# A transformer block with a routed feed-forward: router weights held in the array, transposes behind a dense block, low halves one by one, output stores on another queue

**Profile.** The page is one execution under the profiler, slowest core; times in us unless marked ns, Lnnn a source line. Parts: engine busy times, 40 slices in busy tenths (PEclk is TensorE's granted clock), DMA queues, the critical chain, the costliest instruction groups (busy, mean ns, idle before and its releaser), DMA issues. The chain is left out here.

```text
span 1699.1 us, 24557 instructions
## 1 busy us (share of the span) xinstructions
PE 1649.5 (97%) x8005; PEld 986.1 (58%) x8005; DVE 953.3 (56%) x1422; ACT 716.3 (42%) x817; POOL 869.1 (51%) x394
## 2 busy tenths in 40 slices
PE   8999999999999999999999999999988799999998
PEld 6788888876454554555545555555434577445443
DVE  4534444447777777777777777777788645000010
ACT  4221112222565556555655655555663321222222
POOL 3020000022988889888988898889896333000030
PEclk9999999999999999999999999999999899999999
DMA  7475566565237333324232423332900335557742
GB/s 266 154 244 203 187 203 207 185 185 163 67 99 269 91 92 85 96 71 109 67 96 76 109 62 96 88 97 62 320 26 0 125 124 198 173 180 254 272 150 74
DMA packets 126138, 238.88 MB, mean 141 GB/s; under 512 B 11056, under 2 KB 43824, under 8 KB 118272
## 3 DMA queue, kind: packets, MB, share of 16 engines
q1 hardware_dynamic: 63248, 159.78, 31.8%
q10 hardware_dynamic: 59904, 68.69, 11.6%
q0 software_dynamic: 2928, 9.64, 1.7%
HBM read 152.08 MB, written 85.98 MB: 140 GB/s over the span
## 5 line engine op out<-in xcount | busy, mean ns | idle before, releaser
L824 POOL TENSOR_TENSOR pool_sum<-pool_sum,prob 128x1024 f32<-128x1024 f32 x304 | 729.3, 2399 | 59.0 <-ACT prob L860 34.4
L1017 DVE TENSOR_REDUCE mx<-psum 128x1 f32<-128x512 f32 x968 | 606.3, 684 | 187.1 <-PE psum L916 185.4
L860 ACT ACTIVATE prob<-psum 128x1024 f32<-128x1024 f32 x512 | 505.4, 1023 | 344.9 <-PE psum L945 332.0
L916 PE MATMUL psum<-ks,qmax 96*128 96x512 f32 x968 | 372.2, 430 | 0.3
L928 PE MATMUL psum<-prob,vh 128*32 128x512 f32 x2048 | 336.1, 600 | 0.1
L928 PE MATMUL psum<-prob,ones 128*32 128x512 f32 x704 | 333.3, 599 | 0.0
L945 PE MATMUL psum<-qexp,ks 98*128 98x512 f32 x1024 | 325.0, 400 | 8.4 <-ACT prob L860 8.4
L916 PEld LDWEIGHTS psum<-ks,qmax 96*128 96x128 f32 x968 | 181.4, 187 | 204.7 <-issue 120.9
L945 PEld LDWEIGHTS psum<-qexp,ks 98*128 98x128 f32 x1024 | 185.2, 189 | 52.8 <-ACT prob L860 19.1
L928 PEld LDWEIGHTS psum<-prob,vh 128*32 128x32 f32 x2048 | 75.8, 109 | 176.1 <-issue 123.2
L471 POOL TENSOR_TENSOR AL<-q_raw,AH 128x2048 fp32r<-128x2048 f32 x1 | 4.6, 4607 | 255.5 <-ACT AH L534 255.5
(11 more groups left out here) (210 smaller groups left out, 1628.8 us busy)
## 6 DMA issues: line engine op xcount, KB each, us to landing
ks<-kh_scratch SPq DMA_DIRECT2D x120, 256.0 KB, 4.0
kh_scratch<-khi ACTq DMA_DIRECT2D x16, 1024.0 KB, 4.3
kl_scratch<-klo ACTq DMA_DIRECT2D x16, 1024.0 KB, 6.3
v_scratch<-vsb ACTq DMA_DIRECT2D x16, 1024.0 KB, 5.1
vh<-v_scratch SPq DMA_DIRECT2D x16, 1024.0 KB, 4.9
ring<-w1T_dram SPq DMA_DIRECT2D x16, 1024.0 KB, 6.2
ring<-w2T_dram SPq DMA_DIRECT2D x16, 1024.0 KB, 9.9
craw<-ctxT_dram SPq DMA_DIRECT2D x15, 1024.0 KB, 5.5
```

The costliest lines, as they stand in the source:

```text
L824: eng.tensor_tensor(pool_sum[u][:, :, :], so_far, pair, ALU.add).then_inc(pool_added, 1)
L860: eng.activation(prob[:, at:at + 2, :], psum[:, 2 * b:2 * b + 2, :], ACT.Exp)\
L916: ins = eng.matmul(psum[:, bank, :], qmax[n][0:3 * E, qt * P:(qt + 1) * P], ks[n][0:3 * E, kc * CH:(kc + 1) * CH], start=True, stop=True)
L1017: ins = eng.tensor_reduce(mx[:, qt, kc:kc + 1], psum[:, RING[at[2]], :], AX.X, ALU.max)
```

**Starting point.**

| what | value |
|---|---|
| median of 3 runs | 1700.53 us (1699.28 to 1701.59) |
| the profiled execution's own time | 1700.81 us |
| its span | 1699.1 us |
| TensorE, VectorE, ScalarE, GpSimd busy | 97%, 56%, 42%, 51% of the span |
| first matmul of the three dense products (WA) starts | 1343.13 us |
| VectorE first reads the router's logits | 1402.37 us |
| granted TensorE clock, 1343 to 1349 us | 0.50 |
| granted TensorE clock, 1388 to 1394 us | 0.97 |
| granted TensorE clock, 1394 to 1407 us | 0.50 |
| granted TensorE clock, 1407 to 1440 us | 1.00 |
| first transpose of a token tile starts | 1446.92 us |

**Task.**

```python
x = x + xattn(_layernorm(x), ctx, ctx, ...)      # 16 heads, 8192 keys
x = x + attn(_layernorm(x), W_qkva, gamma)       # below
x = x + ffn(_layernorm(x), gate_w, w1, w2, shared_gu, shared_down)

def attn(x, W_qkva, gamma):
    xn = x / max(norm(x), EPS) * d ** 0.5 * gamma
    q, kv, a = split(xn @ W_qkva.T, 3)
    y = associative_scan(y_t = sigmoid(a_t) * y_(t-1) + kv_t)
    return q * y

def ffn(x, gate_w, w1, w2, shared_gu, shared_down):
    probs = softmax(x @ gate_w.T)                # 16 experts: the router
    topv, topi = top_k(probs, 4)
    W = scatter(topv / sum(topv), topi)
    h = silu(einsum('th,eih->tei', x, w1))
    routed = einsum('tei,ehi,te->th', h, w2, W)
    gate, up = split(x @ shared_gu.T, 2)
    return routed + silu(gate) * up @ shared_down.T
```

**Change tried.** The router's product is turned round: its weights (`gh`, `gl`, 16 columns) are the standing operand and the tokens run through, so that 12 matmuls of 512 columns replace 48 of 16 columns; the logits come out as 16 rows. ScalarE copies these rows to SBUF, TensorE runs SG's first block, and then four transposes bring the logits into the form that VectorE reads. GpSimd starts its low halves (`split_lo`) only when all rows of the second norm are written (`dve_xn` at 2 x TT). SD's products wait for the first of the shared expert's four `y` blocks in place of all four, and VectorE makes each low half `hl` after the next `y` block. The products that nobody reads, between SD and the tiles, are 20 in place of 16. The output stores, and the wait for them, move from SyncE's queue to GpSimd's, behind its gathers.

```diff
@@ -1138,6 +1138,7 @@
             eq_ = sb3("eq", [P, TT, NEXP, NEXP])
             before = sb3("before", [P, NEXP, NEXP])
             rank = sb3("rank", [P, TT, NEXP])
+            logit_rows = sb3("logit_rows", [NEXP, T])
             wt = sb3("wt", [P, TT, NEXP])
 
             below = sb3("below", [P, P])
@@ -1199,6 +1200,8 @@
             tables_set = sem("tables_set")
             dve_keep = sem("dve_keep")
             dve_chosen = sem("dve_chosen")
+            pe_logits = sem("pe_logits")
+            act_logits = sem("act_logits")
             pe_placed = sem("pe_placed")
             dve_slots = sem("dve_slots")
             dve_table = sem("dve_table")
@@ -1229,14 +1232,14 @@
                 return n % 4
 
             OUT_WE, OUT_A, OUT_KV, OUT_Q = TT, 2 * TT, 3 * TT, 4 * TT
-            OUT_LOG, OUT_G, OUT_U, OUT_D = 4 * TT + 1, 5 * TT + 1, 6 * TT + 1, 7 * TT + 1
+            OUT_G, OUT_U, OUT_D = 5 * TT, 6 * TT, 7 * TT
             last_use = (OUT_A, OUT_KV, OUT_Q, OUT_G, OUT_U, OUT_D)
 
 
             HBANK, YBANK, HTBANK, XTBANK = (0, 5), (1, 2), (3, 4), (6, 7)
             UBANK = (4, 5, 6, 0)
             SHARED = 1
-            SMALL = 7
+            SMALL, LROWS = 7, 6
             returned = (gate, y, XN, AH)
 
             block = ctx.enter_context(nc.Block())
@@ -1287,10 +1290,6 @@
                 for j in range(TILES):
                     eng.wait_ge(s_y[j % 2], 16 * (j // 2 + 1))
                     eng.sem_inc(tile_stored, 1)
-                for t in range(TT):
-                    eng.wait_ge(dve_acc, TT * (TOPK - 1) + t + 1)
-                    eng.dma_start(out[t * P:(t + 1) * P, :], X[:, t, :]).then_inc(s_out, 16)
-                eng.wait_ge(s_out, 16 * TT)
 
             @block.gpsimd
             def _(eng):
@@ -1310,6 +1309,7 @@
                                   pattern=[[-1, NEXP], [1, NEXP]], channel_multiplier=0).then_inc(tables_set, 1)
                 eng.affine_select(out=below[:, :], in_=below[:, :], compare_op=ALU.is_gt, fill=0.0, base=0,
                                   pattern=[[1, P]], channel_multiplier=-1).then_inc(tables_set, 1)
+                eng.wait_ge(dve_xn, 2 * TT)
                 for n in range(NS):
                     split_lo(eng, n, n % 2, slot(n))
 
@@ -1335,6 +1335,10 @@
                                                in_offset=bass.IndirectOffsetOnAxis(
                                                    ap=slot_i[:, t * TOPK + n:t * TOPK + n + 1], axis=0),
                                                bounds_check=TILES * P - 1, oob_is_err=False).then_inc(s_back[n], 16)
+                for t in range(TT):
+                    eng.wait_ge(dve_acc, TT * (TOPK - 1) + t + 1)
+                    eng.dma_start(out[t * P:(t + 1) * P, :], X[:, t, :]).then_inc(s_out, 16)
+                eng.wait_ge(s_out, 16 * TT)
 
             @block.scalar
             def _(eng):
@@ -1361,12 +1365,14 @@
                 for k in range(KT):
                     eng.wait_ge(pe_tr, 3 * KT + k + 1)
                     eng.activation(AH[:, k, :], psum[:, k, :], ACT.Copy).then_inc(act_hi, 1)
+                eng.wait_ge(pe_logits, 1)
+                eng.activation(logit_rows[:, :], psum[0:NEXP, LROWS, :], ACT.Copy).then_inc(act_logits, 1)
                 preload(eng, ACT.Exp)
                 eng.wait_ge(dve_logits, 1)
                 eng.activation(pe[:, :, :], pr[:, :, :], ACT.Exp).then_inc(act_pe, 1)
                 preload(eng, ACT.Silu)
                 for m in range(KT):
-                    eng.wait_ge(pe_out, OUT_LOG + m + 1)
+                    eng.wait_ge(pe_out, OUT_Q + m + 1)
                     eng.activation(gate[:, m, :], psum[:, m, :], ACT.Silu).then_inc(act_sg, 1)
                 for m in range(KT):
                     eng.wait_ge(dve_gu, m + 1)
@@ -1453,12 +1459,16 @@
                 transpose_pe(eng, 2 * TT)
                 eng.wait_ge(act_gh, 1)
                 eng.wait_ge(dve_gl, 1)
+                product3(eng, psum[0:NEXP, LROWS, :], gh, gl, AH, AL, slice(0, NEXP), ready=(act_hi, dve_lo, 2 * KT))\
+                    .then_inc(pe_logits, 1)
+                h_, l_ = weights(SG)
+                product3(eng, psum[:, 0, :], h_, l_, AH, AL, slice(0, P)).then_inc(pe_out, 1)
+                eng.wait_ge(act_logits, 1)
                 for t in range(TT):
-                    ins = product3(eng, psum[:, SMALL, t * NEXP:(t + 1) * NEXP], AH, AL, gh, gl,
-                                   slice(t * P, (t + 1) * P), ready=(act_hi, dve_lo, 2 * KT) if t == 0 else None)
-                ins.then_inc(pe_out, 1)
-                h_, l_ = weights(SG)
-                for m in range(KT):
+                    ins = eng.transpose(psum[:, SMALL, t * NEXP:(t + 1) * NEXP], logit_rows[:, t * P:(t + 1) * P],
+                                        ident[0:NEXP, 0:NEXP])
+                ins.then_inc(pe_logits, 1)
+                for m in range(1, KT):
                     product3(eng, psum[:, m, :], h_, l_, AH, AL, slice(m * P, (m + 1) * P)).then_inc(pe_out, 1)
 
 
@@ -1479,11 +1489,11 @@
                         eng.wait_ge(act_sg, UBANK[m] + 1)
                     product3(eng, psum[:, UBANK[m], :], h_, l_, AH, AL, slice(m * P, (m + 1) * P)).then_inc(pe_out, 1)
                 h_, l_ = weights(SD)
-                eng.wait_ge(dve_gu, KT)
+                eng.wait_ge(dve_gu, 1)
                 for t in range(TT):
                     product3(eng, psum[:, SHARED + t, :], hh, hl, h_, l_, slice(t * P, (t + 1) * P),
                              ready=(act_hs, dve_hs, 0)).then_inc(pe_out, 1)
-                with_we(eng, 16, HBANK[1])
+                with_we(eng, 20, HBANK[1])
 
                 def transpose_tokens(j):
                     eng.wait_ge(s_xg[j % AHEADX], 16 * (j // AHEADX + 1))
@@ -1605,7 +1615,7 @@
 
 
                 logits = psum[:, SMALL, 0:TT * NEXP].rearrange("p (t e) -> p t e", e=NEXP)
-                eng.wait_ge(pe_out, OUT_LOG)
+                eng.wait_ge(pe_logits, 2)
                 link(eng, eng.tensor_reduce(r1[:, :], logits, AX.X, ALU.max))
                 eng.tensor_tensor(pr[:, :, :], logits, over_experts(r1[:, :]), ALU.subtract).then_inc(dve_logits, 1)
                 eng.wait_ge(act_pe, 1)
@@ -1668,14 +1678,18 @@
                 link(eng, eng.tensor_tensor(part[:, :, :, :], pick[:, :, :, :], of_slots(wt[:, :, :]), ALU.mult))
                 link(eng, eng.tensor_reduce(weight[:, :, :], part[:, :, :, :], AX.X, ALU.add))
 
+                def low_shared(m):
+                    eng.wait_ge(act_hs, m + 1)
+                    eng.tensor_tensor(hl[:, m, :], y[:, m, :], hh[:, m, :].bitcast(F32), ALU.subtract)\
+                       .then_inc(dve_hs, 1)
+
                 for m in range(KT):
                     eng.wait_ge(act_sg, m + 1)
                     eng.wait_ge(pe_out, OUT_G + m + 1)
                     eng.tensor_tensor(y[:, m, :], gate[:, m, :], psum[:, UBANK[m], :], ALU.mult).then_inc(dve_gu, 1)
-                for m in range(KT):
-                    eng.wait_ge(act_hs, m + 1)
-                    eng.tensor_tensor(hl[:, m, :], y[:, m, :], hh[:, m, :].bitcast(F32), ALU.subtract)\
-                       .then_inc(dve_hs, 1)
+                    if m > 0:
+                        low_shared(m - 1)
+                low_shared(KT - 1)
                 for t in range(TT):
                     eng.wait_ge(pe_out, OUT_U + t + 1)
                     eng.tensor_tensor(X[:, t, :], X[:, t, :], psum[:, SHARED + t, :], ALU.add).then_inc(dve_x3, 1)
```

**Estimate beforehand.** Behind the attention a chain of waits alternating between norms, dense products, routing and tiles was taken to bound the kernel; gains of 5.8, 7.2 and 4.4 us sum to 17.4, giving 1683.1 us, range 1679.5 to 1688.

**Outcome.** Faster: a run takes 1.0% less time than it did.

The changed kernel takes 1683.26 us in the median of four runs (1681.06 to 1685.27), the kernel before 1701.06 us beside it. The ratio is 0.9895 with a 95% interval of 0.9878 to 0.9913: 17.8 us less. The profiled execution took 1685.27 us, the longest of the four, with a span of 1683.5 us.

The account below looks back on a forecast made before the run.

Parts of the forecast that it names:

- The second norm: Second norm's row writes: with GpSimd held back, rows written at 1332.6 us, first low half releases the first dense product; gain 5.8 us.
- Routing: Router to counting products: SG's remaining three blocks cover VectorE's 8.05 us, so counts start 6.3 to 9.1 us earlier; 7.2 taken.
- the two states of the clock: Router's twelve matmuls and SG's first block: end at 1398 at full clock, 1400.5 if the clock falls as before.
- the full-clock case: Router's twelve matmuls and SG's first block end at 1398 us; upper end of the counts' 6.3 to 9.1 us gain.
- The end: Output stores at the kernel's end: on GpSimd's queue they disappear under the tiles, span ends with last tile's store; 4.4 us less.
- The shared expert: SD ahead of the tiles: GpSimd's scatter follows from the counts, not from SD, so the earlier SD brings nothing.
- The way to slower: Second norm's row writes slow by themselves, product 2.5 us late, clock low through SG, stores save nothing: about 1703 us; slower 0.02.

**Why the prediction held, and which step of it was short.**

The prediction was 1683.1 us with a range of 1679.5 to 1688; 1683.26 us were measured. It added three gains: 5.8 us at the second norm, 7.2 us in routing, 4.4 us at the end.

**The second norm: right, and slightly short.** It said that the four row writes lose 8 us to GpSimd's low halves, so that with GpSimd held back the first low half becomes what the first dense product waits for, 5.8 us earlier. The writes went from 10.29 to 1.91 us and the product came 5.91 us earlier. With only GpSimd's wait taken out again, the kernel took 1689.95 us, 6.7 more, and the writes 10.30 us. The prediction did not count that the dense products behind it would spend less time at half clock: the stretch up to the transposes of `y` became 1.22 us shorter in the profiled execution (36.46 to 35.24 us). How much of that comes from the wait is open, as it was 35.89 without the wait and once 36.04 with it. The Trainium skill (SBUF — State Buffer, Who interferes with whom) describes an exclusive lock on ports that VectorE and GpSimd share, held for a whole instruction when VectorE is in a two-port mode; VectorE operations with at most one SBUF input, outside those modes, do not need these ports. The trace agrees: four writes from SBUF to SBUF took 10.29 us beside two low halves of 9.18 together, while operations on one PSUM and one SBUF tensor kept 2.73 us for four beside GpSimd. That the writes ran in a two-port mode is inferred from this; no run shows the mode.

**Routing: the right size at the end, but the step that named the reason was short.** The prediction put the gain down to the four blocks of SG, the shared expert's first dense product, standing on TensorE ahead of the counting products, the two small products that count the tokens of each expert. It gave 6.3 to 9.1 us for the two states of the clock and took 7.2, a value between them that no row gives. Measured were 9.17 us up to the counting products, the full-clock case. Most of it is the clock. Before, TensorE ran 13.5 us of this stretch at a granted clock of 0.50: the remaining 39 of the router's 48 narrow matmuls, 8.3 us in place of 4.3 at the full-clock spacing of 0.11 us, and SG's 48 matmuls, 13.6 us in place of 11.2. That is 6.4 of the 9.2 us. The other 2.8 are the new product's 12 wide matmuls, 2.8 us in place of the 6.1 that the narrow ones would take at full clock, less 0.5 for the transposes.

The main cause shows best where the narrow product was kept and only put behind SG's first block: its 48 matmuls ran at full clock, 5.3 us, the clock was low for 3.7 us behind them, and the kernel took 1683.25 us, as with the whole change. With the narrow product ahead of SG, as it had been, the clock was low for 10.4 us and the kernel took 1690.66. So it is the wide block ahead that gave the time back, and turning the product round is one way to have wide matmuls there. Counted in the traces from the second norm to the last copy of an output, the order alone is worth 5.0 us (352.70 to 347.71); in the two profiled executions the rest of the 7.4 us lies ahead of the norm, in code that is the same in both. What turning the product round adds is 1.6 us there (347.71 to 346.10), and nothing that the times show. Why narrow matmuls are followed by a lower clock stays open. Putting the transposes straight behind the router moved the counting products by only 0.7 us.

Of the 9.17 us, 1.2 were lost behind it in the profiled execution: 0.39 as VectorE's own chain became the last ahead of `slot_i`, the slot numbers for GpSimd's scatter; 0.21 in the scatter and its loads; 0.63 at the first tile at half clock. The prediction had none of these. That 7.2 came close to the 7.9 us left is luck: taking 7.2 where 9.17 was due made up for the missing losses.

**The end: right.** It said that the output is finished some 31 us ahead of the stores, and that on GpSimd's queue the stores vanish under the tiles that nobody reads, for 4.4 us. With the stores back on SyncE's queue the kernel took 1687.55 us, 4.3 more.

**The shared expert: right.** It said that an earlier SD, the shared expert's last product, brings nothing, since the tiles wait for the scatter. With its old waits, low halves and 16 unread products the kernel took 1683.14 us.

Undoing the router's product, GpSimd's wait, the stores' queue and the shared expert's part, each alone, cost 7.4, 6.7, 4.3 and -0.1 us, 18.3 together; the whole change is worth 17.8. The parts add up within the scatter of the runs, as stretches that follow one another on one path should. The way to slower, that the row writes are slow by themselves, did not come: they took 1.91 us.

**What to carry to other kernels.**

Where a short operation in the profile takes exactly as long as another engine's long one beside it, ask which of the two has slack, and let that one start second. Read the granted clock by stretch before a gain is put down to the number of instructions: here 48 narrow matmuls ahead of a dense stage cost time in themselves and in the stage behind them, and one wide block ahead of them was enough to get most of it back. Stores at the end belong behind what they need, not behind a queue that first counts work nobody reads.

**What was not expected of the hardware.**

- The clock fell to 0.50 during or right after the narrow matmuls in all three traces that have them, 1.5, 3.9 and 5.4 us after they began (the last as wide matmuls were beginning to follow), though between them TensorE's rows show no pause above 0.15 us. It did not fall in any trace in which 12 wide matmuls stood in their place, nor at the 0.68 us stop for the logit rows.
- At the first tile the clock was low in every trace but one: the first products took 4.52 to 5.79 us, and 3.69 only in the kernel whose shared expert was as before, with 16 unread products. The pauses ahead of the tile were alike (2.33 to 3.27 us of idle time, 2.67 in that one), and the kernel before the change had 16 as well and took 5.15. What decides it stays open; no run isolated it.
- The part ahead of the change, the same code in all kernels, ended anywhere from 1330.63 to 1333.43 us into the span. A difference below 2 us therefore shows in stretches of the traces and not in the times.
